# Later tiles' plan and first loads moved into the gap tiles, last stage joined to the experts' block, values copied by ScalarE

**Trace summary.** The page is one execution under the profiler, slowest core; times in us unless marked ns, Lnnn a source line. Parts: engine busy times, 40 slices in busy tenths (PEclk is TensorE's granted clock), DMA queues, the critical chain, the costliest instruction groups (busy, mean ns, idle before and its releaser), DMA issues. The chain is left out here.

```text
span 960.3 us, 21927 instructions
## 1 busy us (share of the span) xinstructions
PE 773.5 (81%) x6606; PEld 449.9 (47%) x6607; DVE 645.6 (67%) x2376; ACT 552.0 (57%) x1077; POOL 474.3 (49%) x540
## 2 busy tenths in 40 slices
PE   3478786889999999988998998989924999999800
PEld 1122232233333345554554564677713877878600
DVE  3766768868788778897888886566422555555435
ACT  3588876866555656765675674655511444434336
POOL 3566655573452543764676376675450233333316
PEclk9555555555555569988999996999975999999955
DMA  5343333208310011221122112223225232323264
GB/s 167 121 132 103 92 103 114 62 29 278 124 39 2 29 40 18 41 48 22 24 41 46 24 30 51 29 46 56 40 39 149 35 49 36 46 33 49 25 206 153
DMA packets 69244, 66.53 MB, mean 69 GB/s; under 512 B 5536, under 2 KB 62752, under 8 KB 69152
## 3 DMA queue, kind: packets, MB, share of 16 engines
q1 hardware_dynamic: 55872, 50.86, 17.4%
q0 software_dynamic: 13280, 14.49, 10.9%
HBM read 34.04 MB, written 31.29 MB: 68 GB/s over the span
## 5 line engine op out<-in xcount | busy, mean ns | idle before, releaser
L978 DVE CUSTOM_DVE_ANT_0 unused<-bank,mask 128x384 f16<-128x384 f32 (+3 forms) x512 | 235.5, 484 | 73.9 <-PE bank L1316 70.5
L832 ACT ACTIVATE pT<-bank 128x512 f16<-128x512 f32 (+1 forms) x384 | 200.9, 531 | 120.7 <-PE bank L1325 120.0
L1325 PE MATMUL bank<-qT,kT 32*128 32x384 f16 (+3 forms) x512 | 178.6, 395 | 27.1 <-ACT pT L832 26.3
L1316 PE MATMUL bank<-kT,qT 32*128 32x384 f16 (+3 forms) x512 | 178.3, 397 | 8.1 <-DVE nmax L978 7.5
L637 POOL TENSOR_SCALAR_AFFINE_SELECT pT<-pT 128x512 f16<-128x512 f16 x128 | 85.3, 711 | 128.1 <-ACT pT L832 127.7
L1743 POOL DMA_INDIRECT expert_rows<-y_sb,dest x36 | 56.0, 1555 | 139.5 <-DVE y_sb L1866 103.2
L1418 PE MATMUL bank<-tile_xT,gu_part 128*128 128x256 f16 (+1 forms) x616 | 93.6, 298 | 6.0 <-DVE stage L1162 6.0
L1906 PE MATMUL bank<-xT,gu_part 128*128 128x256 f16 (+1 forms) x792 | 95.4, 279 | 2.4 <-issue 1.4
L1325 PEld LDWEIGHTS bank<-qT,kT 32*128 32x128 f16 x512 | 39.7, 98 | 117.5 <-issue 63.2
L1356 PEld LDWEIGHTS bank<-va,pT 128*128 128x128 f16 x1280 | 49.5, 102 | 93.0 <-issue 67.5
L1906 PEld LDWEIGHTS bank<-xT,gu_part 128*128 (+1 forms) x792 | 78.5, 101 | 18.3 <-issue 3.8
(11 more groups left out here) (196 smaller groups left out, 1443.9 us busy)
## 6 DMA issues: line engine op xcount, KB each, us to landing
expert_rows<-tile_in SPq DMA_DIRECT2D x1, 8192.0 KB, 26.6
stage<-wg SPq DMA_DIRECT2D x8, 688.0 KB, 4.1
stage<-wu SPq DMA_DIRECT2D x8, 688.0 KB, 4.1
stage<-wd SPq DMA_DIRECT2D x8, 640.0 KB, 4.3
ys<-expert_rows SPq DMA_DIRECT2D x16, 256.0 KB, 5.7
out<-res SPq DMA_DIRECT2D x16, 256.0 KB, 2.1
tile_in<-dispatch_rows SPq DMA_DIRECT2D x21, 130.0 KB, 2.2
xin<-dispatch_rows SPq DMA_DIRECT2D x18, 130.0 KB, 2.2
```

The lines of the kernel that those rows point to most:

```text
L832: sc.activation(pT[:, lo:hi], ST_BANK[i % 2][:, 0:hi - lo], ACT.Exp, scale=1.0 / INV_SCALE).then_inc(p_ready, 1)
L978: last = v.tensor_tensor_reduce(out=unused[:, i % 2, at:at + n], in0=S_BANK[i % 2][:, at:at + n], in1=mask[:, T - n:T], scale=-1.0, scalar ...
L1316: last = mm(S_BANK[i % 2][:, at:at + n], qT[32 * j:32 * j + 32, g, P * qt:P * (qt + 1)], kT[32 * j:32 * j + 32, g, 0:n], start=True, stop= ...
L1325: last = mm(ST_BANK[i % 2][:, at:at + n], kT[32 * j:32 * j + 32, g, P * kt:P * (kt + 1)], qT[32 * j:32 * j + 32, g, P * kt:T], start=True, ...
```

**Timings so far.**

| what | value |
|---|---|
| median of three runs | 961.22 us |
| profiled execution: its own time, its span | 962.14 us, 960.3 us |
| mean granted TensorE clock | 0.766 of full speed |
| busy over the span: PE, DVE, ACT, POOL | 773.5, 645.6, 552.0, 474.3 us |
| 700 to 713 us: PE busy | 2.37 us |
| 713 to 745 us: PE busy | 10.76 us |
| 745 to 912 us: PE busy | 160.85 us |
| 912 to 961 us: PE, DVE, ACT, POOL busy | 0, 21.0, 22.1, 19.3 us |

**Reference program.**

```python
B, T, D = 8, 512, 256            # 4096 tokens of width 256
# attention: 16 heads of 16; experts: E = 8, F = 688, each token to K = 2 of them
def attn(h):                     # float16 weights
    q, k, v = heads((h @ wq.T + bq) * 0.25), heads(h @ wk.T + bk), heads(h @ wv.T + bv)
    p = softmax(q @ k.T + causal_mask).astype(float16)
    return merge(p @ v) @ wo.T + bo

def ffn(x):                      # float32 weights
    w, idx = top_k(x @ Ws + bs, 2);  w = softmax(w)
    y = sum over the two experts e of a token: w_e * ((silu(x @ Wg[e]) * (x @ Wu[e])) @ Wd[e])
    return y

x = x + layernorm(attn(layernorm(x)))
x = x + layernorm(ffn(layernorm(x)))
```

**Patch.** The plan of the 18 later tiles, the padding rows and the loads of the first two of them are made in the first block: the plan on VectorE after gap tile 5, the padding rows after gap tiles 3 and 4, the transfers on the SP queue. GpSimd's order there changes (half of the last scatter goes ahead of the store of gap tile 4), and the store of the last gap tile moves into the second block. `combine` becomes the end of `experts`: the results are loaded over the experts' weights, normalised and added in place, and each is stored from its own place; the square roots and reciprocals are taken for two pieces at once. The copy of the values out of the matmul bank goes from VectorE to ScalarE; VectorE still adds their bias. The new plan does the same operations as the old one, on buffers of attention that are free by then. The diff, cut to its core:

```diff
+def last_early_rows(keep):
+
+    return keep["rows"][:, 2:4, :, :].rearrange("p t r w -> p (t r w)")[:, 0:(TS // P) * D].rearrange(
+        "p (t d) -> p t d", d=D)
+
+
+def first_later_rows(keep, j):
+
+    return keep["rows"][:, j, :, :]
...
-        gap_y = pT[:, 0:2 * (TS // P) * D].bitcast(F32).rearrange("p (t d) -> p t d", d=D)
+        gap_y = qT[:, 0:2, :].rearrange("p g t -> p (g t)").bitcast(F32).rearrange("p (t d) -> p t d", d=D)
+        pads = pT[:, 0:E * (TS // P) * W].bitcast(F32).rearrange("p (e t w) -> p e t w", t=TS // P, w=W // 2)
...
-            return y_sb if n < WOVEN or (n - WOVEN) % 2 else gap_y
+            return y_sb if n < WOVEN or (n - WOVEN) % 2 else gap_y if n < EARLY_TILES - 1 else last_early_rows(keep)
...
+                sp.wait_ge(pad_ready, 1)
+                for e in range(E):
+                    row = sp.value_load(fill_u[0:1, e:e + 1], min_val=0, max_val=ROWS - TS)
+                    sp.dma_start(xs_dram[bass.ds(row, TS), :].rearrange("(p t) w -> p (t w)", p=P),
+                                 pads[:, e, :, :].rearrange("p t w -> p (t w)")).then_inc(padded, 16)
                 sp.wait_ge(x1_out, 16 * B + 16)
                 sp.wait_ge(zeros_out, 16)
                 sp.wait_ge(keep["cleared"], 16)
+                sp.wait_ge(keep["table_ready"], 1)
+                sp.wait_ge(padded, 16 * E)
+                sp.wait_ge(keep["scattered"], 16 * TOP * QT * B)
+                for j in range(2):
+                    row = sp.value_load(keep["table"][0:1, 0, j:j + 1], min_val=0, max_val=ROWS - TS)
+                    sp.dma_start(first_later_rows(keep, j), xs_dram[bass.ds(row, TS), :].rearrange("(t p) d -> p t d", p=P)
+                                 ).then_inc(keep["xin_in"][j], 16)
...
-                for n in range(WOVEN + 1, WOVEN + 5):
-                    store_tile(n)
-                    take_tile(n + 2)
+                store_tile(WOVEN + 1)
+                take_tile(WOVEN + 3)
+                pool.wait_ge(xn_ready, B)
+                wait_filled(pool, ("xnT", B - 1))
+                gp.iota(iota_m, [[TS, M_MAX]], base=0, channel_multiplier=0, **any_f).then_inc(later_consts, 1)
+                gp.iota(iota_i, [[1, LATER_TILES]], base=0, channel_multiplier=0, **any_f).then_inc(later_consts, 1)
+                gp.iota(iota9, [[1, E + 1]], base=0, channel_multiplier=0, **any_f).then_inc(later_consts, 1)
+                gp.memset(one9, 1.0).then_inc(later_consts, 1)
+                gp.iota(pad_ids, [[TS, E], [1, TS // P]], base=B * T, channel_multiplier=TS // P, **any_f
+                        ).then_inc(later_consts, 1)
+                store_tile(WOVEN + 2)
+                take_tile(WOVEN + 4)
+                store_tile(WOVEN + 3)
+                take_tile(WOVEN + 5)
                 pool.wait_ge(slot_ready, B)
                 pool.wait_ge(copy_ready, B)
                 scatter_rows(gp, keep, xs_dram, 0, 2)
+                store_tile(WOVEN + 4)
+                take_tile(WOVEN + 6)
+                scatter_rows(gp, keep, xs_dram, 1, 2)
                 store_tile(WOVEN + 5)
-                scatter_rows(gp, keep, xs_dram, 1, 2)
-                store_tile(WOVEN + 6)
 
             @block.scalar
             def _(act):
...
+                    elif what == "v":
+                        if of:
+                            act.wait_ge(v_out, of)
+                        last = sc.activation(v16[:, :, :].rearrange("p t c -> p (t c)"), misc(key)[:, 0:QT * J * HD], ACT.Copy)
...
+                    if n == EARLY_TILES - 1:
+                        act.wait_ge(keep["scattered"], 16 * TOP * QT * B)
...
-                                if what != "v":
-                                    evict(what, of)
+                                evict(what, of)
...
-                def take_v(grp):
+                def bias_v(grp):
 
                     key = ("v", grp)
-                    wait_filled(dve, key)
-                    if grp:
-                        dve.wait_ge(v_out, grp)
-                    v.tensor_copy(v16[:, :, :], misc(key)[:, 0:QT * J * HD].rearrange("p (t c) -> p t c", t=QT)
-                                  ).then_inc(taken(key), 1)
                     wait_taken(dve, key)
                     g = grp % G
...
+                def later():
+
+                    fill, following, n_ = keep["fill"], keep["next"], LATER_TILES
+                    lch.link(v.tensor_tensor(count, fill[:, :], following[:, 0:E], ALU.subtract))
...
+                    v.tensor_copy(keep["table"][:, 0, :], later_row)
+                    v.tensor_copy(keep["table"][:, 1, :], later_ownc).then_inc(keep["table_ready"], 1)
...
+                    if m == 3:
+                        dve.wait_ge(later_consts, 5)
+                        lch.link(v.memset(pads, 0.0))
+                        lch.link(v.tensor_copy(pads.bitcast(U32)[:, :, :, D // 2], pad_ids))
                     if m == 4:
                         for at in range(len(AT_SLOTS)):
                             slots(B - 1, at)
+                        wait_taken(dve, ("ranks", B - 1))
+                        v.tensor_copy(fill_u, keep["fill"][:, :]).then_inc(pad_ready, 1)
+                    if m == 5:
+                        later()
 
...
+        ys = gu_part[0][:, 0:2 * N * TT * D].bitcast(F32).rearrange("p (n t d) -> p n t d", n=N, t=TT)
...
-                sp.wait_ge(pad_ready, 1)
-                for e in range(E):
-                    row = sp.value_load(fill_u[0:1, e:e + 1], min_val=0, max_val=ROWS - TS)
-                    sp.dma_start(xs_dram[bass.ds(row, TS), :].rearrange("(p t) w -> p (t w)", p=P),
-                                 pads[:, e, :, :].rearrange("p t w -> p (t w)")).then_inc(padded, 16)
-                sp.wait_ge(table_ready, 1)
-                sp.wait_ge(padded, 16 * E)
-                sp.wait_ge(keep["scattered"], 16 * TOP * QT * B)
-                for j in range(2):
-                    load(0, j)
-
...
+                for j in range(2):
+                    sp.wait_ge(ys_out[j], 16 * TT * ((NTILE - j + 1) // 2))
+                for n in range(N):
+                    sp.dma_start(ys[:, n, :, :], ys_v[n, :, :, :]).then_inc(ys_in[n], 16)
+                for n in range(N):
+                    sp.wait_ge(fin, n + 1)
+                    sp.dma_start(out_v[n, :, :, :], ys[:, n, :, :]).then_inc(stored, 16)
+                sp.wait_ge(stored, 16 * N)
...
+                n = EARLY_TILES - 1
+                pool.wait_ge(keep["tile_y_ready"], n + 1)
+                pool.wait_ge(keep["ys_early"], 32 * n)
+                for t in range(TT):
+                    gp.indirect_dma_start(
+                        out=ys_dram[:, :], in_=last_early_rows(keep)[:, t, :], in_offset=None,
+                        out_offset=bass.IndirectOffsetOnAxis(ap=keep["dest"][n % 2][:, t:t + 1], axis=0),
+                        compute_op=ALU.add,
+                    ).then_inc(keep["ys_early"], 16)
...
-                for j in range(2):
-                    pool.wait_ge(ys_out[j], 16 * TT * ((NTILE - j + 1) // 2))
+
+                pool.wait_ge(x1_in, 16)
+                for n in range(N):
+                    pool.wait_ge(nrm_ready, n + 1)
+                    gp.tensor_tensor(ys[:, n, :, :], ys[:, n, :, :], x1_all[:, n * TT:(n + 1) * TT, :],
+                                     ALU.add).then_inc(fin, 1)
...
+                def normalise(m):
+                    act.wait_ge(shift_ready, m + 1)
+                    for n in range(PAIR * m, PAIR * m + PAIR):
+                        for t in range(TT):
+                            last = sc.activation(ys[:, n, t, :], ys[:, n, t, :], ACT.Identity,
+                                                 bias=shift[:, n, t:t + 1], scale=rstd[:, n, t:t + 1])
+                        last.then_inc(nrm_ready, 1)
...
+                for m in range(N // PAIR):
+                    moments(PAIR * m)
+                    if m:
+                        inverse(m - 1)
+                    moments(PAIR * m + 1)
+                    if m:
+                        offset(m - 1)
+                    variance(PAIR * m)
+                    variance(PAIR * m + 1)
+                inverse(N // PAIR - 1)
+                offset(N // PAIR - 1)
...
-def combine(nc, sb, sem, spare, x1_all, x1_in, ys_dram, out):
...
-                for n in range(N):
-                    sp.dma_start(ys[:, n, :, :], ys_v[n, :, :, :]).then_inc(ys_in[n], 16)
-                for n in range(N):
-                    sp.wait_ge(fin, n + 1)
-                    sp.dma_start(out_v[n, :, :, :], res[n % 2][:, :, :]).then_inc(stored[n % 2], 16)
-                for j in range(2):
-                    sp.wait_ge(stored[j], 8 * N)
...
-                pool.wait_ge(x1_in, 16)
-                for n in range(N):
-                    j = n % 2
-                    if n >= 2:
-                        pool.wait_ge(stored[j], 16 * (n // 2))
-                    pool.wait_ge(nrm_ready, n + 1)
```

(137 more changed lines are left out.)

96 lines of the change are left out of this document (3 added, 93 removed).

**After the run.** The kernel now needs 3.9% less time.

The changed kernel takes 923.12 us, the median of ten runs (919.08 to 928.46), against 961.47 us for the kernel before (956.87 to 963.41, ten runs as well). The ratio is 0.961, with a 95% interval of 0.9583 to 0.9636. That is 38 us less.

The account below looks back on a forecast made before the run. No full engine was taken to limit the kernel around the change; two seams were limited by waits running one after another. Sum: 961.2 - 19 + 1 - 12 - 2 = 929 us, range 918 to 941.

Parts of the forecast that it names:

- The seam: Between gap tiles and experts' block: TensorE starts near 714.5 us instead of 733.4, 19 us less, with 1 us charged.
- the end of GpSimd's queue: Before the barrier after the gap tiles: GpSimd's last store of that stage at about 707 us instead of 710.3.
- The barrier: Between gap tiles and experts' block: the next stage again begins 6.7 us after GpSimd's last store is issued.
- The charge of 1 us for the plan on VectorE: In the gap tiles: the plan's chain takes a few us of VectorE between tiles, charged as 1 us.
- The last stage: At the kernel's end: less barrier wait and additions in place end it near 948 us instead of 960, 12 us less.
- The pacing by two buffers: In the old last stage: two result buffers make GpSimd do two additions of 1.13 us every 3.4 us; in-place additions avoid store waits.
- the reserve for VectorE's statistics and the transfers: In the last stage: sixteen additions take 18 us, but statistics and 8 MB of transfers need perhaps 22 to 25 us.
- The barrier's removal: Between the last scatter-add (issued by 913.1 us) and the result loads (918.6): about 1.6 us goes.
- The values: In attention: matmuls wait 6.2 us for VectorE's copy; ScalarE pays about 0.4 us per copy; 2 us off, sign uncertain.
- The way to the other side: In attention: ScalarE's copies delay exponentials, TensorE stays longer at lower clock; costs 35 us against 30 gained, ending at 966.

**Why the prediction was right.**

The prediction was 929 us, in a range of 918 to 941; the kernel takes 923.1 us, down from 961.5 (ratio 0.961). The main cause is the seam between the gap tiles and the experts' block. TensorE stood idle there for 31.0 us and now stands idle for 9.7. With the whole seam put back alone the kernel took 944.5 us, 21.4 us more. The second cause is the last stage: 52.4 us became 37.7, and with the old block put back alone the kernel took 940.5 us, 17.4 more. The two together are 38.8 us, as much as the whole gain.

- **The seam, forecast at 19 us off and 1 us charged.** The mechanism was right: padding transfers and loads stood one after another behind the barrier. The old timeline shows eight padding transfers issued over 8.1 us and landed at 731 us, while the plan was ready at 725.1. Mis-sized was the end of GpSimd's queue, put at about 707 us; it was 703.2. These two can't be subtracted, since the profiled execution of the changed kernel reached its gap tiles 2.6 us earlier; counted from the end of the last gap matmul, the forecast was 4.6 us and the measurement 2.2, and that is the 2.4 us by which the seam gave more than 19 (the barrier opened 0.5 us later than assumed, and the first transpose followed it 0.5 us sooner). What shortened the queue is that its last store left for the next block: with that store in front of the barrier again and the new order kept, the queue ended 9.3 us after the last gap matmul, against 7.9 in the kernel before, and TensorE's idle time was 16.4 us.
- **The barrier, taken to open 6.7 us after GpSimd's last transfer.** It opened 7.2 us after it. In the six variants it opened 6.8 to 7.4 us after it; with the last store in front it was still 6.8, though SyncE and ScalarE had then been done for over 13 us. So the distance that the forecast carried over holds within 0.7 us, and it is GpSimd's queue that has to be emptied early.
- **The charge of 1 us for the plan on VectorE.** The gap tiles took 1.2 us longer, and with the whole seam put back they did not (73.9 us against 75.2). VectorE began the next hidden block 1.1 us late behind the plan, and TensorE waited 0.8 us for it.
- **The last stage, forecast at 12 us off, 14.6 measured.** The pacing by two buffers was right: with the wait for stores put back alone, the additions came two per 3.4 us again and 11.5 us returned. Too cautious was the reserve for VectorE's statistics and the transfers, 22 to 25 us for sixteen additions; they ran end to end in 17.8 us. The barrier's removal was too small at 1.6 us: the loads now follow the last scatter-add by 2.4 us instead of 5.5. Missing was a cost: the first addition comes 2.2 us later after the loads begin. By the trace 0.6 us of it is the root that waits for two pieces, and 1.5 us the reciprocal that VectorE now takes only after the third piece's statistics; neither was run apart.
- **The values, forecast at 2 us off, sign uncertain.** ScalarE's copy brought the first expert tile forward by about 3 us (333 against 336.5 us), and four matmul waits from 6.2 to 2.6 us. In the times this is not seen: with the copy back on VectorE the kernel took 927.0 us, ratio 0.962 (0.9575 to 0.9665), which can't be told from 0.961. The trace pair differs by 2.6 us at the start of the gap tiles, close to the forecast, but there executions of the same attention code lie 12 us apart, so that this agreement is luck.
- **The way to the other side** did not happen. It was that ScalarE's copies hold up the exponentials and lengthen the time at the lower clock. TensorE's wait for the exponentials between 30 and 330 us was 27.7 us in the changed kernel and 26.1 us with the copy on VectorE (26.3 in the kernel before), so the copies cost about 1.6 us there, against 3.6 us gained. The granted clock in that stretch was 0.50 with either.

The terms summed to 32 us and the traces differ by 38.0; the 6 us are 2.4 at the seam, 2.6 at the end, and about 1 in attention and the tiles.

In the additions' stretch one small thing can be read. VectorE's offset, which reads two operands from SBUF, took 0.14 us before GpSimd's additions began and 0.51 to 0.66 us beside them in five of six cases (0.24 in the last), while two of its statistics, with one operand each, took 0.71 to 0.75 us throughout. The Trainium skill, "SBUF — State Buffer", section "Who interferes with whom", says that a VectorE instruction with two SBUF inputs contends with a GpSimd instruction that reads SBUF. The trace agrees, and so does that of the kernel before: 0.14 us in GpSimd's pauses, 0.69 to 1.03 us beside its additions in most cases. It cost nothing, since GpSimd's additions never waited.

**What to carry to other kernels.**

At a barrier between stages, find the engine whose queue empties last and take work out of it, or put its last item on the other side; here one store in front of the barrier cost 6.8 us, 3.4 us of issue and 3.7 us of wait for the landing of the one before it. Then look at what the next stage does before its first matmul, and ask of each piece whether its inputs were known earlier: here eight small serial transfers (8.1 us) weighed more than the arithmetic beside them (5 us). Where a stage alternates two buffers into stores, compare the period (3.4 us for two pieces) with the work (2.3 us); writing in place, over buffers that are dead by then, removes the wait.

To see a gain of a few microseconds in a kernel whose clock scatters, set the mark in the trace before the scatter begins.

**What the runs showed of the hardware that was not expected.**

**A barrier costs about 7 us behind indirect transfers.** The block after the gap tiles began 6.7 us after GpSimd's last indirect transfer in the kernel before, 7.2 us in the changed one, and 6.9, 6.8 and 7.0 us with the seam back, with the store in front and with the loads behind. GpSimd has no wait for that transfer's landing in its program there. The other barrier, in front of the old last stage, opened 5.5 us after GpSimd's last transfer (5.8 with that block put back), though there the program does wait for the landing. Without it the loads start 2.4 us after the transfer. What fills the time, the landing or the change of block itself, was not tried.

**A third of the idle time left the clock just as low.** TensorE worked at full clock before the seam (granted 1.00 from 690 to 701 us, its 2.4 GHz level). The windows of the changed kernel after its 9.7 us of idleness, in the columns named above:

```profile
711.00:715.00 4.00, 3.17 (x17) 2.11 (x15) 0.00 (x0) 0.60 (x1) 3.23 (x3) 0.50 0.73 209
```

One microsecond at a time from there:

```profile
715.00:716.00 1.00, 1.00 (x7) 0.73 (x5) 0.00 (x0) 0.31 (x1) 0.00 (x0) 0.50 1.02 279
716.00:717.00 1.00, 1.00 (x10) 0.81 (x9) 0.68 (x1) 0.28 (x1) 0.00 (x0) 0.84 1.07 296
717.00:718.00 1.00, 1.00 (x12) 0.90 (x10) 0.23 (x2) 0.81 (x2) 0.00 (x0) 1.00 1.11 274
```

It restarts at 710.6 us at 0.50, the 1.2 GHz level, and is back at 1.00 between 716 and 717 us. After the 31 us of idleness it restarted at 733.4 us and was back between 740 and 741. The first tile's 44 up-projections took 7.04 us, the second's 5.08; after 31 us of idleness they had taken 7.63 and 5.08. The Trainium skill, "TensorE: Matmul & The Clock Gate", section "What's actually happening", says that TensorE falls to 1.2 GHz when idle. The trace agrees, and so shortening the seam gave back its idle time but only 0.6 us of the slow restart.

**The clock scatters between executions of the same instructions.** Up to 330 us all eight traces have a granted clock of 0.50 from 30 us on, and the same code stands within 1 us of itself. From 330 to 620 us the mean granted clock ranged from 0.87 to 0.95 over the six traces with the same attention code, and the gap tiles began between 621.2 and 633.4 us. What decides it was not found.
